# Attention over eight batches: reordered GpSimd work, side jobs at other steps, values without the key-mask product

### Which function is being tuned?

```python
Q = relu(queries @ Wq.T + bq); K = relu(keys @ Wk.T + bk); V = relu(values @ Wv.T + bv)
scores = einsum('bhqd,bhkd->bhqk', Qh, Kh) / sqrt(dh)
key_mask = sign(abs(keys.sum(-1)))
scores = where(key_mask == 0, NEG, scores)      # per key
scores = where(causal == 0, NEG, scores)
attn = softmax(scores) * query_mask             # query_mask = sign(abs(queries.sum(-1)))
out = einsum('bhqk,bhkd->bhqd', attn, Vh) + queries
out = gamma * (out - mean) / (std(ddof=1) + 1e-8) + beta
```

### Which lines change?

Both inputs' low parts now stand together near the top of GpSimd's list; the leaving rows follow them, one pass of the list later than before. V's bias is added in place; clipping writes straight into `v_op` (no product with the key mask, and the column of ones is set once), and the value sum is taken from `v_op`, behind K's last low part. The key-mask row, the value sum and the maxima stand at other steps, the last pass has a table of its own, and ScalarE makes the high part of xT at step 5 and of K's second half at step 19. VectorE no longer makes `key_mask`.

```diff
-SIDE = {0: ("O", 3), 1: ("M", 1), 2: ("V", 0), 4: ("V", 1), 5: ("O", 0), 6: ("VS", 0), 7: ("V", 2), 9: ("K", 0),
-        10: ("O", 1), 11: ("M", 0), 12: ("Q", 0), 14: ("V", 3), 15: ("O", 2), 16: ("KM", 0), 17: ("K", 1), 19: ("Q", 1)}
+SIDE = {0: ("O", 3), 2: ("V", 0), 3: ("M", 1), 4: ("V", 1), 5: ("O", 0), 7: ("V", 2), 8: ("VS", 0), 9: ("K", 0),
+        10: ("O", 1), 12: ("Q", 0), 13: ("M", 0), 14: ("V", 3), 15: ("O", 2), 17: ("K", 1), 18: ("KM", 0), 19: ("Q", 1)}
+
+SIDE_END = {0: ("O", 3), 1: ("M", 1), 5: ("O", 0), 10: ("O", 1), 15: ("O", 2), 18: ("O", 3)}
-IN_STEPS = {3: "K", 8: "Q"}
-HIGH = {0: ("Q", 1, 0), 10: ("K", 0, 1), 13: ("Q", 0, 1), 18: ("K", 1, 1)}
+IN_STEPS = {3: "K", 5: "Q"}
+HIGH = {0: ("Q", 1, 0), 10: ("K", 0, 1), 13: ("Q", 0, 1), 19: ("K", 1, 1)}
...
             def value_sum(b):
-                pool.wait_ge(read["V"], nth("V", b, NT - 1))
-                pool.wait_ge(mask_ready, 2 * (b + 1))
-                if b >= 1:
-                    for q in range(NT):
-                        steps.add(g.tensor_tensor(v_raw[:, q, 0:D], v_raw[:, q, 0:D], bv_sb[:, 0:D], ALU.add))
-                    steps.wait()
-                for q in range(NT):
-                    steps.add(g.tensor_scalar(v_raw[:, q, 0:D], v_raw[:, q, 0:D], 0.0, None, ALU.max))
-                steps.wait()
+                clipped = v_op[b % 2][:, :, :, 0:DH]
+                pool.wait_ge(v_op_ready, V_OP * (b + 1))
                 if b >= 1:
                     pool.wait_ge(made["VS"], nth("VS", b - 1))
                 for q in range(2):
-                    steps.add(g.tensor_tensor(v_sum_in[:, q, :], v_raw[:, q, 0:D], v_raw[:, 2 + q, 0:D], ALU.add))
+                    steps.add(g.tensor_tensor(v_sum_in[:, q, :].rearrange("p (h d) -> p h d", d=DH), clipped[:, q],
+                                              clipped[:, 2 + q], ALU.add))
...
+            def add_bias(b):
+                pool.wait_ge(read["V"], nth("V", b, NT - 1))
+                pool.wait_ge(mask_ready, b + 1)
+                for q in range(NT):
+                    steps.add(g.tensor_tensor(v_raw[:, q, 0:D], v_raw[:, q, 0:D], bv_sb[:, 0:D], ALU.add))
+
             def values(b):
+
                 if b >= 2:
                     pool.wait_ge(pv_done, (b - 1) * GROUPS * PV_STEPS)
                 for q in range(NT):
-                    g.tensor_tensor(v_op[b % 2][:, q, :, 0:DH], v_raw[:, q, 0:D].rearrange("p (h d) -> p h d", d=DH),
-                                    key_mask[:, q:q + 1].unsqueeze(2).to_broadcast([P, H, DH]), ALU.mult)\
-                        .then_inc(v_op_ready, 1)
-                g.tensor_copy(v_op[b % 2][:, :, :, DH:DH + 1],
-                              key_mask[:].unsqueeze(2).unsqueeze(3).to_broadcast([P, NT, H, 1])
-                              ).then_inc(v_op_ready, 1)
+                    g.tensor_scalar(v_op[b % 2][:, q, :, 0:DH], v_raw[:, q, 0:D].rearrange("p (h d) -> p h d", d=DH),
+                                    0.0, None, ALU.max).then_inc(v_op_ready, 1)
...
             for t in range(B):
                 b = t + 1
...
                 if b < B:
                     input_low("K", b)
+                    input_low("Q", b)
+                if t >= 3:
+                    leave(t - 3)
                 if t >= 1:
                     addend(t - 1)
                     residual(t - 1, 0)
-                if b < B:
-                    input_low("Q", b)
-                if t >= 1:
                     residual(t - 1, 1)
                 if b < B:
                     low("K", b, 0)
                     low("Q", b, 0)
-                    value_sum(b)
+                    add_bias(b)
                 if t >= 1:
                     residual(t - 1, 2)
                 if b < B:
+                    steps.wait()
+                    values(b)
                     low("K", b, 1)
-                    values(b)
-                if 2 <= t < B - 1:
-                    leave(t - 2)
+                    value_sum(b)
...
-                v.tensor_scalar(key_mask[:], v_raw[:, :, D], 0.0, None, ALU.not_equal).then_inc(mask_ready, 1)
```

More of the change, by code:

```diff
@@ L165, in xattn @@
         v_raw = sb("v_raw", [P, NT, D + 1], F32)
-        key_mask = sb("key_mask", [P, NT], F32)
         no_key = sb("no_key", [P, NT], BF16)
@@ L257, in xattn @@
         N_BLANK = 5
-        LOW, V_OP = 2, NT + 1
+        LOW, V_OP = 2, NT
         WARM = 14
@@ L271, in side_of @@
                 return ("O", GROUPS - 1), B - 1
-            job = SIDE.get(m)
+            job = (SIDE if t < B else SIDE_END).get(m)
             b = batch_of(job, t) if job else -1
@@ L471, in values, with blank_values @@
                 for q in range(NT):
-                    g.tensor_tensor(v_op[b % 2][:, q, :, 0:DH], v_raw[:, q, 0:D].rearrange("p (h d) -> p h d", d=DH),
-                                    key_mask[:, q:q + 1].unsqueeze(2).to_broadcast([P, H, DH]), ALU.mult)\
-                        .then_inc(v_op_ready, 1)
-                g.tensor_copy(v_op[b % 2][:, :, :, DH:DH + 1],
-                              key_mask[:].unsqueeze(2).unsqueeze(3).to_broadcast([P, NT, H, 1])
-                              ).then_inc(v_op_ready, 1)
+                    g.tensor_scalar(v_op[b % 2][:, q, :, 0:DH], v_raw[:, q, 0:D].rearrange("p (h d) -> p h d", d=DH),
+                                    0.0, None, ALU.max).then_inc(v_op_ready, 1)
+            def blank_values(i):
+                steps.done(g.memset(v_op[i][:], 0.0))
+                steps.done(g.memset(v_op[i][:, :, :, DH:DH + 1], 1.0))
             def addend(b):
@@ L508, in leave @@
                 pool.dma_start(out[b].rearrange("(n p) d -> p n d", p=P), y[:]).then_inc(out_done, 16)
+            low("Q", 0, 1)
+            blank_values(0)
+            pool.wait_ge(read["V"], NT)
+            values(0)
             value_sum(0)
-            steps.done(g.memset(v_op[0][:], 0.0))
-            low("Q", 0, 1)
-            values(0)
             max_ones(pool, 1)
@@ L518, in _ @@
                     .then_inc(w_low_ready, 1)
-            steps.done(g.memset(v_op[1][:], 0.0))
+            blank_values(1)
             for t in range(B):
@@ L603, in evacuate @@
                     if i == 0:
-                        act.wait_ge(mask_ready, 2 * b)
+                        act.wait_ge(mask_ready, b)
                         act.wait_ge(v_op_ready, V_OP * b)
-                        act.wait_ge(v_sum_ready, b)
                     nc.scalar.activation(v_raw[:, i, :], ps_side[:, 0:D + 1], ACT.Copy).then_inc(read[kind], 1)
@@ L714, in key_masks @@
                 if b >= 1:
-                    dve.wait_ge(v_op_ready, V_OP * b)
                     dve.wait_ge(made["KM"], nth("KM", b - 1))
-                v.tensor_scalar(key_mask[:], v_raw[:, :, D], 0.0, None, ALU.not_equal).then_inc(mask_ready, 1)
                 v.tensor_scalar(no_key[:], v_raw[:, :, D], 0.0, NO_KEY, ALU.is_equal, ALU.mult).then_inc(mask_ready, 1)
@@ L897, in side @@
                 elif kind == "KM":
-                    pe.wait_ge(mask_ready, 2 * (b + 1))
+                    pe.wait_ge(mask_ready, b + 1)
                     for n_tile in range(NT):
```

### What did one profiled run look like?

The page is one execution under the profiler, slowest core; times in us unless marked ns, Lnnn a source line. Parts: engine busy times, 40 slices in busy tenths (PEclk is TensorE's granted clock), DMA queues, the critical chain, the costliest instruction groups (busy, mean ns, idle before and its releaser), DMA issues.

```text
span 422.1 us, 10177 instructions
## 1 busy us (share of the span) xinstructions
PE 367.4 (87%) x3860; PEld 221.3 (52%) x3860; DVE 315.4 (75%) x636; ACT 290.5 (69%) x374; POOL 287.1 (68%) x431
## 2 busy tenths in 40 slices
PE   8668599999999999899989998999989987887850
PEld 7345366656565655556555565566555544443420
DVE  4545477676789886988698877877698859887836
ACT  5278948777777776778767875777777864577641
POOL 6785358666857598839984898659983995105860
PEclk9955689999999999999999998999999997999995
DMA  5685045233522345133514253233513232000111
GB/s 187 139 220 156 0 155 179 79 100 130 177 79 86 121 137 171 51 114 115 181 54 128 82 179 126 72 134 128 180 50 104 68 126 68 2 2 5 51 50 51
DMA packets 28768, 44.70 MB, mean 106 GB/s; under 512 B 4496, under 2 KB 11280, under 8 KB 28720
## 3 DMA queue, kind: packets, MB, share of 16 engines
q1 hardware_dynamic: 26096, 39.07, 28.7%
q0 software_dynamic: 1328, 3.81, 3.2%
q10 hardware_dynamic: 1296, 1.18, 1.0%
HBM read 13.76 MB, written 4.19 MB: 43 GB/s over the span
## 4 chain that ended last, share of the span: by engine, by line
PE 34%; POOL 24%; DVE 19%; ACT 11%; issue 8%; SPq 2%; DMA 1%; POOLq 0%; DVEq 0%; ACTq 0%
DVE block_max L725 9%; PE ps_o L988 8%; PE ps_s L933 6%; PE ps_side L895 5%; PE ps_t L957 4%; POOL v_raw L458 4%; ACT probs L565 4%; POOL y L506 3%; POOL y L503 3%; POOL v_raw L455 3%; PE ps_side L878 3%; POOL v_op L472 3%; ACT stack_Q L639 2%; PE ps_s L965 2%; PE ps_side L912 2%
## 5 line engine op out<-in xcount | busy, mean ns | idle before, releaser
L725 DVE TENSOR_REDUCE block_max<-ps_s 128x8 f32<-128x1024 f32 x160 | 194.4, 1219 | 49.1 <-PE ps_s L965 47.7
L565 ACT ACTIVATE probs<-ps_t 128x1024 f32<-128x1024 f32 x150 | 153.4, 1023 | 75.0 <-PE ps_t L965 73.7
L988 PE MATMUL ps_o<-probs,v_op 128*32 128x512 f32 (+3 forms) x1024 | 89.7, 445 | 5.5 <-ACT probs L565 5.5
L933 PE MATMUL ps_s<-stack_K,stack_Q 53*128 53x384 f32 (+3 forms) x512 | 85.3, 393 | 8.3 <-DMA stack_Q<-parts_q 5.4
L933 PEld LDWEIGHTS ps_s<-stack_K,stack_Q 53*128 53x128 f32 x512 | 43.9, 199 | 67.4 <-issue 53.7
L957 PE MATMUL ps_t<-stack_Q,stack_K 55*128 55x384 f32 (+2 forms) x480 | 66.3, 334 | 7.0 <-ACT probs L565 6.9
L496 POOL TENSOR_TENSOR acc<-acc,base 128x256 f32<-128x256 f32 x31 | 22.7, 731 | 42.1 <-DVE acc L768 41.0
L957 PEld LDWEIGHTS ps_t<-stack_Q,stack_K 55*128 55x128 f32 x480 | 41.1, 189 | 14.9 <-ACT probs L565 13.3
L965 PE MATMUL ps_s<-triangle,select 64*128 64x128 bf16 (+1 forms) x680 | 47.4, 219 | 0.0
L439 POOL TENSOR_TENSOR parts_q<-proj_q,parts_q 128x256 fp32r<-128x256 f32 x30 | 21.2, 729 | 26.4 <-ACT parts_q L594 26.3
L965 PE MATMUL ps_t<-triangle,select 64*128 64x128 bf16 (+1 forms) x600 | 38.6, 207 | 0.0
(11 more groups left out here) (135 smaller groups left out, 613.5 us busy)
## 6 DMA issues: line engine op xcount, KB each, us to landing
stack_K<-parts_k SPq DMA_DIRECT2D x96, 128.0 KB, 2.8
stack_Q<-parts_q SPq DMA_DIRECT2D x92, 128.0 KB, 2.7
ctxT_sb<-in_ctxT SPq DMA_DIRECT2D x8, 512.0 KB, 3.5
xT_sb<-in_xT SPq DMA_DIRECT2D x8, 512.0 KB, 4.2
x_sb<-in_x SPq DMA_DIRECT2D x8, 512.0 KB, 3.5
out<-y POOLq DMA_DIRECT2D x7, 512.0 KB, 4.9
stack_Q<-parts_q ACTq DMA_DIRECT2D x4, 128.0 KB, 5.1
stack_K<-no_key_row SPq DMA_DIRECT2D x32, 8.0 KB
```

Source lines behind the costliest of these rows:

```text
L565: nc.scalar.activation(probs[:, slot:slot + 2, :], t_banks(b, j)[:], ACT.Exp, scale=SCALE).then_inc(p_ready, 1)
L725: v.tensor_reduce(dst, ps_s[n % 2][:].rearrange("p b (c k) -> p b c k", k=P), AX.X, ALU.max)\
L933: mm(banks[:, s, c:c + w], q_s[rows, pair, tile * P:(tile + 1) * P], k_s[rows, pair, 0:w], start=(k == 0), stop=False, skip_group_check=True)
L988: last = mm(ps_o[r * VC:(r + 1) * VC, S - w:S], v_op[b % 2][:, tile, 4 * group + r, :], probs[:, slot, c:c + w], start=(tile == 0), stop=( ...
```

### How long did it take before?

| | |
|---|---|
| median of 3 runs | 420.12 us (419.84 to 423.85) |
| the profiled execution's own time | 424.02 us |
| span of the profiled execution | 422.1 us |
| TensorE matmul (PE) busy | 367.4 us, 87% |
| VectorE (DVE) busy | 315.4 us, 75% |
| ScalarE (ACT) busy | 290.5 us, 69% |
| GpSimd (POOL) busy | 287.1 us, 68% |
| granted TensorE clock, mean | 0.939 |

### What did the forecast say?

TensorE was taken as the next limit: its idle time of 1.39 us in six batches, 8.3 us, gives 411.8 us; a later 0.73 us, 4.4 us more, gives 407.4 us. Taken: 411.0 us, range 404.0 to 420.0 us.

### Faster or slower?

The edit cost 2.7% of the run time.

The changed kernel took 436.27 us (median of 4 runs, 429.34 to 442.75), against 419.98 us before: 1.0272 times the time before, 95% interval 1.0181 to 1.0362. It is slower.

What follows compares the result with a forecast made beforehand.

Steps and rivals of the forecast that it cites:

- a gain on GpSimd: GpSimd's stretch ahead of the last residual quarter: 8.9 us of work taken out or merged, against 2.4 us needed.
- The late residual held VectorE's statistics: VectorE's step 3 statistics wait for GpSimd's last residual quarter, 14.5 us in six waits; residual some 4 us earlier ends this.
- TensorE's idle time, 8.3 us in all: TensorE waiting for a score bank behind VectorE's late score maxima: 1.39 us in each of six batches comes back.
- The input low parts keep slack to their projections, and the leaving rows to their next use: GpSimd's reordered list: both results still come in time for their readers; no size given.
- The rival: Key-mask row, step 16 to 18, late for step 0: 16 us lost against 8.3 us gained, 427.8 us; chance 0.12.

### Why was the prediction wrong?

Forecast were 411.0 us (404.0 to 420.0), faster with 0.66; measured were 1.0272 times the time before (1.0181 to 1.0362), with a median of 436.27 us. The main cause of the loss is the key-mask row's move from step 16 to step 18: with that job alone put back the changed kernel took 424.91 us, 1.0052 times the time before. Two steps failed: the forecast's sum put that move at nothing, and it counted a gain on GpSimd that a wait further along the same path took back.

- **The late residual held VectorE's statistics, and the new order would end that: right.** The wait fell from 14.5 to 0.8 us, and the residual came 5 us earlier (4 us were forecast).
- **TensorE's idle time, 8.3 us in all, would come back: right in mechanism and near in size, but not in this kernel.** With the mask at step 16, the first maxima at step 11 and their DMA ahead of the x load in SyncE's queue, the changed kernel took 415.89 us, 0.9847 of the time before: 1.53% of 422.44 us is 6.5 us gained. At full clock five of its batches took 44.5 us each where most of the later ones before took 45.6 us, 1.1 us less, against 1.39 us forecast.
- **The input low parts keep slack to their projections, and the leaving rows to their next use: this step failed, and it kept the gain away.** It looked only at the readers of those two results. What was moved too is the addend, now behind the leaving rows. It frees the buffer for the x load, and in SyncE's queue K's stack and the maxima stand behind that load, Q's stack, the mask and the next context load behind those. The x load went from 24.7 to 17.0 us ahead of ScalarE's read of the last Q projection. TensorE then waited 9.5 us for the maxima at step 16. With all side jobs at their old steps and GpSimd's new order the kernel took 422.00 us, 0.9971 of the time before (0.9917 to 1.0024): GpSimd's part alone gave no gain that shows. The statistics wait was down to 0.8 us, and TensorE waited 4.8 us for the maxima instead.
- **The key-mask row at step 18 stood outside the sum, as a rival with 427.8 us, a step of 2.28 us lost at each of seven boundaries; slower by over 1% had a chance of 0.12. The sum put that move at nothing: this step failed too, and it made the kernel slower. The rival was right as a mechanism, not in its sizes.** The mask's last DMA was issued 0.4 us behind the read of the last Q projection, where it had been 3.5 us ahead, and TensorE waited 6.9 us in seven waits at step 0, about 1 us each, and 2.2 us for the context load behind it. With the job back at step 16 both waits went, and 2.2 points of the ratio came back (1.0272 less 1.0052), some 9 us and near those 9.1 us. The match is not exact: the wait for the maxima fell too, from 9.5 to 5.9 us, chiefly in batches in which the changed kernel had stretches at half the clock. So the rival's loss of 16 us was too high, and its gain of 8.3 us, which went to other waits, was too.
- **Not foreseen: what a late mask costs depends on the rest of the change.** Moved alone in the old kernel it cost 0.3% (1.0031, 0.9999 to 1.0064): TensorE waited 8.0 us at step 0, and VectorE's statistics wait shrank by 7.0 us, from 14.5 to 7.5 us. So the two waits overlap in part, and taking one away uncovers the other. That this is the whole difference is not shown.
- **Nor that waits are exchanged along one queue.** With the mask at step 16 and the maxima moved ahead of the x load the kernel took 423.91 us, no better than with the mask alone: the maxima were in time, but the queue, busy for 12.3 us and more from step 13 on, brought Q's stack and the mask behind it too late for step 0 at four of seven boundaries. Only with the maxima two steps earlier as well did the time fall, by 2.0 points of the ratio.

SyncE issues strictly in its written order, and a wait at its head holds DMAs that are ready: in the changed kernel the maxima were read out by 192.36 us, and left at 194.17 us, behind an x load that waited until 189.89 us and K's six DMAs. The Trainium skill, in "DMA: Bandwidth & Descriptors", section "Anatomy of one DMA — SWDGE (gpsimd) path", says that the DMA engines wait on no semaphore and that every such wait is taken on the issuing sequencer before dispatch. The trace of the changed kernel agrees: no DMA behind the x load left before GpSimd's addend had ended (236.74 us, issue at 236.77 us).

Open: which of the other moved jobs (second maxima, value sum, K's last high part) cost or help was not tried one by one. How much of the changed kernel's time is the lower granted clock that followed some of the new gaps was not separated either.

### What carries over to other kernels?

When work is moved within an engine's list, follow not only its readers but the buffers that it frees, and from there the queue that waits for them: everything behind that wait in the same in-order DMA queue moves too. Count that queue's issuing time (here 12.3 us and more from the maxima to the mask) against the steps it has, as for an engine. Before booking the gain of a wait that goes, look for a second deadline that the wait was hiding, and leave side jobs that feed DMAs where they are until that is measured.

### What did the runs show of the hardware?

The issuing itself was a resource. A stack DMA of 128 KB held SyncE's queue for about 0.6 us (six in 3.77 us in the changed kernel), and so did a mask DMA of 8 KB (four in 2.63 us), so that the 19 DMAs from the maxima to the mask, of which the four for the mask move little, filled 12.3 us, more than a quarter of a batch's 45 us.

TensorE's granted clock fell after some of the gaps that the change brought. In the profile of the changed kernel, two neighbouring stretches (start and end us, length, busy time of TensorE's matmuls, its weight loads, VectorE, ScalarE and GpSimd, then the granted clock as a share):

```profile
244.00:247.00 3.00, 1.72 (x20) 0.76 (x20) 1.44 (x2) 1.05 (x2) 2.05 (x4) 0.95 0.50 162
247.00:250.00 3.00, 2.97 (x15) 2.19 (x16) 2.12 (x3) 2.06 (x3) 2.96 (x4) 0.50 0.30 105
```

TensorE was busy for 1.72 of 3.00 us at 0.95, behind a wait of 1.60 us for the maxima, and in the next 3 us the clock stood at 0.50, the level of 1.2 GHz. The changed kernel with only the mask put back shows it once, 0.53 behind the gap of 1.52 us at step 16. The kernel before has such stretches too (0.50 from 356 to 359 us), and the one with all three edits, without those gaps, has none from 80 to 380 us. Not every gap was followed by one: the kernel before with only the mask moved to step 18 waited 8.0 us in seven gaps at step 0, the longest 1.2 us, and has none from 80 to 380 us either.
